# Query weights loaded and centred ahead of the keys, values projected and stored one batch at a time

## What was changed

The query's weights become the first load of ScalarE's queue, ahead of the context. The mean product on TensorE and the subtraction on VectorE stand ahead of the keys' products and of the keys' low part. The values are projected, copied and stored one batch at a time: batch 0 behind the first query as before, batch 1 in step 0, behind the query of tile 1, into the bank `r_b`. The sync queue reads batch 0 back first, issues the loads of x and of the output weights, and then waits for batch 1's store, reads it and goes on to the experts' weights.

```diff
-            sp.wait_ge(s["v_stored"], 16)
-            sp.wait_ge(s["filled"], 17)
-            for b in range(BATCH):
+            def value_rows_in(b):
+                sp.wait_ge(s[f"v_stored{b}"], 16)
                 to = v3(v_rows[b], CHUNKS)
...
+            sp.wait_ge(s["filled"], 17)
+            value_rows_in(0)
             sp.dma_start(turned[:, 3:9, :], xt_tiles[:, 3:9, :]).then_inc(s["xt2_in"], 16)
             sp.dma_start(wo[:, :], wot).then_inc(s["wo_in"], 16)
             sp.dma_start(resid_tiles[:, 3:9, :], x_tiles[:, 3:9, :]).then_inc(s["x2_in"], 16)
+            value_rows_in(1)
...
         def _(act):
+            act.dma_start(wq[:, :], wqt).then_inc(s["wq_in"], 16)
             act.dma_start(ctx_t, ctxt).then_inc(s["ctx_in"], 16)
-            act.dma_start(wq[:, :], wqt).then_inc(s["wq_in"], 16)
...
-            copied(v_raw, o_b[0:KEYS, 0:BATCH * DIM], "v_ps", 1, "v_out")
-            act.wait_ge(s["v_out"], 1)
-            act.dma_start(value_rows.rearrange("b (h k) d -> k b h d", k=KEYS),
-                          v_raw.rearrange("k (b h d) -> k b h d", b=BATCH, d=HD)).then_inc(s["v_stored"], 16)
+
+            def values_stored(b, source):
+                copied(v_raw[:, cols(b)], source[0:KEYS, 0:DIM], "v_ps", b + 1, "v_out")
+                act.wait_ge(s["v_out"], b + 1)
+                act.dma_start(value_rows[b].rearrange("(h k) d -> k h d", k=KEYS),
+                              v_raw[:, cols(b)].rearrange("k (h d) -> k h d", d=HD)).then_inc(s[f"v_stored{b}"], 16)
+
+            values_stored(0, o_b)
             for i in range(TILES):
...
                     copied(q_hi[:, :], q_b[:, 0:DIM], "q_ps", i + 2, "q_high")
+                if i == 0:
+                    values_stored(1, r_b)
...
+            dve.wait_ge(s["mean_ps"], 1)
+            tt(v3(wq_c[:, :], KT), v3(wq[:, :], KT), a_b[:, 0:DIM].unsqueeze(1).to_broadcast([P, KT, DIM]),
+               ALU.subtract).then_inc(s["centred"], 1)
             dve.wait_ge(s["k_high"], 1)
             stt(k_raw_lo, r_b[:, 0:2 * BATCH * KEYS], float(HD) ** -0.5, k_raw_hi.bitcast(F32),
                 ALU.mult, ALU.subtract).then_inc(s["k_low"], 1)
-            dve.wait_ge(s["mean_ps"], 1)
-            tt(v3(wq_c[:, :], KT), v3(wq[:, :], KT), a_b[:, 0:DIM].unsqueeze(1).to_broadcast([P, KT, DIM]),
-               ALU.subtract).then_inc(s["centred"], 1)
...
-            def values():
-                pe.wait_ge(s["wv_in"], 16)
-                for b in range(BATCH):
-                    for kt in range(KT):
-                        last = mm(o_b[0:KEYS, cols(b)], ctx_t[:, cols(kt * BATCH + b, KEYS)], wv[:, cols(kt)],
-                                  start=kt == 0, stop=kt == KT - 1)
+            def values(b, to):
+                if b == 0:
+                    pe.wait_ge(s["wv_in"], 16)
+                for kt in range(KT):
+                    last = mm(to[0:KEYS, 0:DIM], ctx_t[:, cols(kt * BATCH + b, KEYS)], wv[:, cols(kt)],
+                              start=kt == 0, stop=kt == KT - 1)
...
+            pe.wait_ge(s["wq_in"], 16)
+            for kt in range(KT):
+                last = mm(a_b[:, 0:DIM], mean_of[:, :], wq[:, cols(kt)], start=kt == 0, stop=kt == KT - 1)
+            last.then_inc(s["mean_ps"], 1)
             pe.wait_ge(s["ctx_in"], 16)
             pe.wait_ge(s["wk_in"], 16)
...
-            pe.wait_ge(s["wq_in"], 16)
-            for kt in range(KT):
-                last = mm(a_b[:, 0:DIM], mean_of[:, :], wq[:, cols(kt)], start=kt == 0, stop=kt == KT - 1)
-            last.then_inc(s["mean_ps"], 1)
             pe.wait_ge(s["centred"], 1)
             queries(0)
-
-            values()
+            values(0, o_b)
...
                     queries(i + 1)
+                if i == 0:
+                    values(1, r_b)
```

More of the change, by code:

```diff
@@ L258, in layer_kernel @@
         "w_in0 w_in1 w_in2 w_in3 split_hi split_lo "
-        "filled masked pads_done k_ps k_high k_low k_masked head_rows v_ps v_out v_stored v_in0 v_in1 v_done "
+        "filled masked pads_done k_ps k_high k_low k_masked head_rows v_ps v_out v_stored0 v_stored1 v_in0 v_in1 v_done "
         "mean_ps centred "
```

## What the kernel has to compute

```python
# x (2, 1024, 256), ctx (2, 77, 256), 16 heads of 16
q = layernorm(x) @ w_q.T
k = ctx @ w_k.T
v = ctx @ w_v.T
attn = softmax(einsum('bqhd,bkhd->bhqk', q, k) * 16 ** -0.5)
x = x + einsum('bhqk,bkhd->bqhd', attn, v).reshape(2, 1024, 256) @ w_o.T
x = x + ffn(layernorm(x))   # 8 experts, top 2, and a shared one
```

## The kernel as it stood

| | |
|---|---|
| median of 3 runs | 299.5 us (299.26 to 300.46) |
| profiled execution, own time | 299.92 us |
| its span | 298.1 us |
| PE busy | 275.3 us (92%) |
| DVE busy | 190.2 us (64%) |
| ACT busy | 164.7 us (55%) |
| chain that ended last | PE 87%, DVE 6%, DMA 3% |
| mean granted TensorE clock | 0.975 |
| value store, issue to landing on the chain | 3.98 us |
| x for tiles 3 to 8 (896 KB each for x and its transpose), issue to landing | 10.9 and 8.9 us |

### Profiler output for the unedited kernel

How to read it: one execution, slowest core, us unless ns; L and a number is a source line. 1 busy time by engine, 2 the same in 40 slices (tenths; PEclk the granted TensorE clock), 3 DMA queues, 4 the chain that set the end, 5 groups by cost and what they waited for, 6 DMA issues and landing times.

```text
span 298.1 us, 6542 instructions
## 1 busy us (share of the span) xinstructions
PE 275.3 (92%) x1976; PEld 242.2 (81%) x1976; DVE 190.2 (64%) x709; ACT 164.7 (55%) x402; POOL 139.8 (47%) x231
## 2 busy tenths in 40 slices
PE   8689999999999999999895999999999999999930
PEld 8478889988888889887774898989888888888820
DVE  0738655556665677778877566677666666654566
ACT  2146887778777655655332356566656555655310
POOL 8002876666668743676760013333333333332520
PEclk9999999999999999999999799999999999999975
DMA  6269733333341010222252223333333333211976
GB/s 230 25 136 390 246 105 103 106 107 104 91 125 39 36 56 1 74 90 78 88 201 84 78 62 104 106 109 110 107 105 98 105 108 110 72 55 56 336 285 222
DMA packets 27325, 35.37 MB, mean 119 GB/s; under 512 B 8124, under 2 KB 18620, under 8 KB 27292
## 3 DMA queue, kind: packets, MB, share of 16 engines
q1 hardware_dynamic: 20688, 24.69, 27.1%
q0 software_dynamic: 3408, 9.41, 8.9%
q10 hardware_dynamic: 3195, 0.85, 1.3%
HBM read 22.07 MB, written 12.87 MB: 117 GB/s over the span
## 4 chain that ended last, share of the span: by engine, by line
PE 87%; DVE 6%; DMA 3%; issue 2%; ACT 1%; SPq 0%; POOL 0%; DVEq 0%; POOLq 0%
PE psum L952 15%; PE psum L954 14%; PE psum L953 14%; PE psum L1022 12%; PE psum L958 9%; PE psum L1011 6%; PE psum L976 5%; PE psum L1038 5%; PE psum L1005 2%; PE psum L1056 2%; DMA value_rows<-hid 1%; PE psum L1085 1%; DVE resid L934 1%; DVE resid L930 1%; PE psum L1090 1%
## 5 line engine op out<-in xcount | busy, mean ns | idle before, releaser
L440 POOL DMA_INDIRECT results<-probs_t,place x39 | 37.4, 959 | 80.0 <-ACT probs_t L546 80.0
L1022 PEld LDWEIGHTS psum<-vals,probs_t 128*128 128x128 f32 x320 | 38.0, 192 | 3.3 <-issue 2.5
L409 POOL TENSOR_TENSOR w_lo<-w_stage,w_hi 128x256 fp32r<-128x256 f32 x54 | 37.8, 730 | 5.9 <-ACT w_hi L487 5.8
L1022 PE MATMUL psum<-vals,probs_t 128*128 128x51 f32 x320 | 39.8, 274 | 0.4 <-DVE vals L609 0.4
L766 DVE TENSOR_REDUCE row_max<-psum 128x16 f32<-128x1232 f32 x16 | 23.0, 1440 | 26.5 <-PE psum L954 26.5
L952 PE MATMUL psum<-w_lo,h_hi 128*128 (+1 forms) x110 | 32.2, 293 | 4.9 <-DVE h_lo L819 4.9
L400 POOL DMA_INDIRECT lists<-rows,dest x32 | 31.7, 991 | 9.5 <-issue 7.6
L531 ACT ACTIVATE act_s<-psum,share 128x256 f32<-128x256 f32 x39 | 18.5, 475 | 31.9 <-PE psum L954 31.9
L819 DVE TENSOR_TENSOR h_lo<-psum,h_hi 128x256 fp32r<-128x256 f32 x55 | 23.3, 423 | 19.8 <-ACT h_hi L462 19.7
L952 PE MATMUL psum<-w_lo,x_hi 128*128 (+1 forms) x82 | 35.7, 435 | 0.0
L954 PE MATMUL psum<-w_hi,x_hi 128*128 (+1 forms) x82 | 32.4, 395 | 0.0
(11 more groups left out here) (162 smaller groups left out, 669.1 us busy)
## 6 DMA issues: line engine op xcount, KB each, us to landing
w_stage<-in_ffn SPq DMA_DIRECT2D x27, 256.0 KB, 2.8
probs<-lists SPq DMA_DIRECT2D x39, 131.0 KB, 2.1
w_hi<-results SPq DMA_DIRECT2D x7, 512.0 KB, 7.5
out_x<-resid SPq DMA_DIRECT2D x7, 256.0 KB, 2.2
lists<-pad_rows SPq DMA_DIRECT2D x9, 131.0 KB, 2.6
x_t<-in_xt SPq DMA_DIRECT2D x1, 896.0 KB, 8.9
resid<-in_x SPq DMA_DIRECT2D x1, 896.0 KB, 10.9
x_t<-in_xt SPq DMA_DIRECT2D x1, 768.0 KB, 5.7
```

What stands on the lines that cost most here:

```text
L409: pool.tensor_tensor(w_lo[:, to], w_stage[:, of], w_hi[:, to].bitcast(F32), ALU.subtract).then_inc(s["split_lo"], 1)
L440: pool.indirect_dma_start(results, bass.IndirectOffsetOnAxis(ap=place[:, j:j + 1], axis=0), y_rows[:, cols(par)], None).then_inc(b_out[par ...
L1022: last = mm(o_b[:, head_base(c) * HV:(head_base(c) + VHEADS) * HV], probs_t[:, cols(c, P)], vals[:, cols(batch * CHUNKS + c, VHEADS * HV)] ...
```

## Measured

Run time went up by 1.1%.

| | before | after |
|---|---|---|
| median of 10 runs | 300.18 us (299.26 to 301.41) | 305.75 us (301.99 to 307.28) |
| ratio, after to before | | 1.0111, 95% interval 1.0065 to 1.0157 |
| profiled execution, own time | 299.92 us | 302.40 us |
| its span | 298.1 us | 300.7 us |
| mean granted TensorE clock | 0.975 | 0.968 |

The kernel became slower, by 1.1% as the ratio has it and by 1.9% as the two medians have it: the ratio leaves out runs over 1.5% above the fastest of the same kernel, which are four of the changed kernel's ten (306.53 to 307.28 us) and none of the kernel before. The trace is of an execution of 302.40 us, 2.5 us above the one of before.

The account below looks back on a forecast made before the run. TensorE, 92% of the span busy, was taken as the limit. Minus 0.4, plus 1.3, minus 0.45 gave 0.4 to 0.5 us later, carried to the end: 299.9 us, within 299.1 to 301.3.

Parts of the forecast that it names:

- Ahead of the first scores it gains 0.4 us: Before the first scores: mean product delays the keys 0.95 us, centring leaves VectorE, scores start about 0.4 us earlier.
- Step 0 gives back 1.3 us: Ahead of the second scores: second batch's projection, ScalarE's copy of the values and its store add about 1.3 us.
- The first product with the values no longer waits 0.45 us: At the first probabilities times values: the 0.45 us wait for values goes, as the first batch is back early.
- the three terms together: Up to the first product with the values: minus 0.4, plus 1.3, minus 0.45, or 0.4 to 0.5 us later.
- TensorE's work is otherwise equal, so the delay should reach the end.: After step 0: equal TensorE work carries the 0.4 to 0.5 us delay to the end, 299.9 us.
- The way to slower: Steps 1 and 2: sync queue waits for the second store, a 2 us stall gives 301.5 us; chance of slower 0.14.

Follow-up runs that it names:

- the early part alone: The kernel before with the query's weights loaded first, mean product and centring ahead of the keys, values still projected together: 300.09 us, ratio 0.9973.

## Afterwards

### Why the prediction was wrong

The prediction was 299.9 us, within 299.1 to 301.3 us. The main cause of the slowdown is a collision of VectorE with GpSimd in step 2 of the attention, about 27 to 31 us into the span, which the prediction did not have. VectorE masks the second batch's values there; in the changed kernel GpSimd makes the low parts of the experts' weights at the same time. The masking with the row maxima behind it then starts the peaks late, TensorE idles 1.46 us, its granted clock falls to 0.50, the lower of its two levels (1.2 of 2.4 GHz), and the step takes 10.38 us instead of 7.31 us. With GpSimd's low parts made to wait for the masking, and nothing else altered, the changed kernel took 300.4 us, a ratio of 0.9997 to the kernel before, where the change itself had 1.0111. With such a collision put into the kernel before, by five extra additions on GpSimd, that one took 303.0 us, a ratio of 1.0094; in its trace 2.41 us arose in that step and 1.7 us later, behind a low clock at 134 to 137 us.

The Trainium skill, "SBUF — State Buffer", section "Who interferes with whom", says that a VectorE instruction with two SBUF inputs contends with a GpSimd instruction that reads SBUF; its section "Summary: rules for kernel authors" has the second one to issue blocked until the first has finished. The traces agree: the masking's first product, which began 0.05 us ahead of GpSimd's first operation, took 0.32 us as it does alone, the two behind it took 0.84 and 0.85 us, and the second of the three ended at 28.91 us, just behind GpSimd's first operation (28.73 us).

Point by point:

- **Ahead of the first scores it gains 0.4 us, with the keys ending 0.95 us later, near 7.8 us.** The step was right in its size, though the two traces (9.93 and 11.38 us) differ by 1.45 us. The first product of a span, behind the warm-up matmuls, ran at about half the later rate in some executions: the same eight matmuls of the keys took 2.42 us in the trace of the kernel before and 1.24 us in that of the changed one, both with a granted clock of 1.00 in the rows. The old order had its first scores at 11.38 us in such a slow start and at 10.39 us in a fast one (the kernel before with GpSimd's extra additions, which begin later). The new order had them at 10.90 us in a slow start (the changed kernel with GpSimd's wait, which also comes later) and at 9.93 us in a fast one. So the change gained 0.46 to 0.48 us, and 1.0 us was the start of the execution. In the slow start with the new order the keys ended at 7.78 us.
- **Step 0 gives back 1.3 us, through the second projection and ScalarE's copy and store.** The first to the second scores took 9.97 us instead of 6.83 us, 3.14 us more. With ten extra matmuls in TensorE's gaps the clock stayed at full level and this stretch took 7.81 us, so the order itself costs 0.98 us, near the term, and 2.16 us were a low granted clock (0.50 between 12 and 18 us) that the prediction did not have. TensorE had been idle 1.15 us ahead of the first scores, and the clock fell during the wait of 1.64 us behind them (0.81 over 11 to 12 us, 0.50 over 12 to 13 us). The Trainium skill, "TensorE: Matmul & The Clock Gate", section "HAM oscillation — how this bites in real kernels", describes a kernel whose waits let the clock fall, so that the work behind each wait starts at half clock; this trace agrees, with 2.08 us instead of 1.16 us for the query of tile 1. But the new order is not needed for it: the clock fell in step 0 in four of the six traces without the extra matmuls, and one of the four has the old order and differs from the kernel before only from step 1 on.
- **The first product with the values no longer waits 0.45 us.** Right: it began 1.05 us behind the second scores instead of 1.58 us. At this product the changed kernel was 1.16 us late (20.95 instead of 19.79 us), where the three terms together gave 0.4 to 0.5 us. With the clock at full level, in the trace with the ten extra matmuls, it was not late at all one step on (third scores at 26.02 us, before 26.04 us).
- **"TensorE's work is otherwise equal, so the delay should reach the end."** This is the step that failed. It treated all behind the first values as shifted as a whole. But the masking moved by 1.16 us later (26.66 to 27.82 us) while the low parts moved 0.43 us earlier (28.30 to 27.87 us), since ScalarE no longer waited for the weights to land: it had idled 1.48 us for them before. The slack between the two, from the end of the masking's copy at 27.55 us to 28.30 us, was 0.75 us and the relative shift 1.59 us. The loss of this step, 3.07 us, is the term that the sum did not have. Neither does a delay simply reach the end. The changed kernel was 4.23 us late at its first gathered rows, where the routed experts' part begins, and 2.6 us late at its end.
- **The way to slower: the second store and read or the weights behind it come late and stall VectorE or ScalarE for 2 us, 301.5 us.** The place was near, the mechanism wrong. The weights were issued 3.31 us later than before (23.01 instead of 19.70 us) but took 3.9 us to land instead of 7.5 us in the median of six, with x for tiles 3 to 8 issued 5.31 us earlier. VectorE was slow while working, not waiting. With the loads left so and only GpSimd moved, the masking was back at 0.79 us.
- **Which part loses.** The split of the values by batch alone gave a ratio of 1.0144, the early part alone 0.9973 with an interval (0.9933 to 1.0013) that holds no change. With the gaps of step 0 filled but without GpSimd's wait the kernel still had 1.0077 (1.0030 to 1.0123), with both 1.0005, and with GpSimd's wait alone 0.9997: a low clock in step 0 explains little of the final time, the collision nearly all of what the ratio shows.

The 1.6 us that the changed kernel wins back late can be seen in TensorE's records at the step from shared to gathered rows. Kernel before, timeline of TensorE:

```profile
163.60 0.41 PE L958 MATMUL psum<-ident,probs 128*128 128x128 f32 x2 [1.45 <-DMA probs<-lists]
...
167.72 0.38 PE L958 MATMUL psum<-ident,probs 128*128 128x128 f32 x2
```

The changed kernel:

```profile
167.83 0.41 PE L967 MATMUL psum<-ident,probs 128*128 128x128 f32 x2 [1.44 <-DMA probs<-lists]
...
170.40 0.38 PE L967 MATMUL psum<-ident,probs 128*128 128x128 f32 x2
```

The kernel before takes 4.12 us between its first two gathered tiles, with a granted clock of 0.77 over 165 to 170 us; the other takes 2.57 us at 1.00. So 1.55 us of a delay of 4.23 us were gone here, because the clock fell in one execution and not in the other behind a wait of the same length. It fell there in six of the eight traces of this case. Why it fell in one and not in another is open.

Open too is what the slowest runs of the changed kernel, near 307 us with a mean clock of 0.95 to 0.96, lost beyond the traced 302.4 us; none of them was traced. The execution that was traced with the split alone was as slow (307.03 us, span 305.3 us). Beside the collision of step 2 and a low clock in step 0 it had two more low clocks that the trace of the changed kernel did not have: one behind a wait of 0.27 us (0.50 over 137 to 139 us), worth 1.6 us, and one at its first gathered rows (0.66 over 170 to 175 us), worth 1.5 us. That the slow runs of the changed kernel lost their time in the same way is not shown.

### What to carry to other kernels

When a change shifts one engine's work by a microsecond, look for pairs of operations on VectorE and GpSimd that lie close together in time, both reading SBUF, and note the slack between them: here 0.75 us of luck (late weights) hid a collision worth 3 us. A wait that keeps the engine off the critical path behind the one on it cost nothing and gave the time back. And a stall of TensorE is to be priced with the low clock behind it: 1.46 us of idle time cost 3.07 us. Before the distance between two traces is put down to a change, see whether they agree ahead of it: here 1.0 us of the 1.45 us at the first scores was the start of the execution.

### What the runs showed of the hardware

- A GpSimd operation of 128x256 that reads SBUF stretched VectorE's fp32 product of 128x160 from 0.32 us to 0.84 and 0.85 us and its copy of 128x30 from 0.18 us to 0.71 us (to 0.58 to 0.61 and 0.47 us beside GpSimd operations of half the size). A product that had begun ahead of GpSimd's operation kept its 0.32 us. GpSimd's own four operations took 3.07 us instead of 2.80 us. VectorE's reduction out of PSUM kept its 1.43 us.
- TensorE's granted clock fell to 0.50 although no single idle stretch ahead of it was longer than 1.64 us, and the same gaps did not always bring it down. The kernel before and the one with GpSimd's extra additions are equal up to step 1 and wait alike in step 0 (1.64 and 0.37 us); the clock stayed at 1.00 in the one and fell to 0.50 in the other. All eight traces have the same wait of 0.27 us somewhere between 129 and 137 us; behind it the clock fell to 0.50 in two (the split alone, the extra additions) and stayed at 1.00 in the other six.
- The start of the kernel is not repeated exactly: the query of tile 0 started between 6.65 and 7.62 us in traces of kernels that are equal up to there. The keys' eight matmuls took 2.42 and 1.32 us in two traces with the same order, at a granted clock of 1.00 in the rows of both.
